# Weight scales from squares on TensorE, merged operand copies, and the low down weights on ScalarE and GpSimd

### What is the reference?

```python
x = x + xattn(layernorm(x), ctx, ctx, Wq, bq, Wk, bk, Wv, bv, Wo, bo)   # softmax(q k^T / sqrt(8)) v, then Wo
def expert_step(acc, w):
    wg, wu, wd = w
    h = silu(x @ wg) * (x @ wu)
    return (acc + h @ wd, None)
x = x + sum_of_experts(layernorm(x))
```

### Which lines change?

- The scale of the weights comes from the largest sum of squares of one column index instead of the largest absolute value: TensorE multiplies each 128-column block of the weights' upper 16 bits, read as bfloat16, by itself (96 matmuls ahead of the first chunk) and the diagonal is taken. There is one scale for all 8 experts, so the second round inside the first chunk and the two-part sum yA are gone, and ScalarE makes yT instead of VectorE.
- The keys of batches 2 and 3 are laid out by GpSimd instead of 24 DMAs; for the later chunks one DMA copies both batches: 12 for keys and 12 for queries of a chunk instead of 24 and 24. The query copies of q_hi start before q_lo is there.
- The low parts of the down weights of experts 1 to 7: ScalarE writes a scaled float32 copy, GpSimd subtracts the high part.
- High part of the later keys on VectorE instead of ScalarE; the layer norm rows of the chunk after next, their transposes and their queries move to earlier units; the order ahead of the first chunk changes; the probabilities of batch 1 have their own tiles.

```diff
-W_TOP = 2.0 ** 13
-H_SCALE = 0.25 / (W_TOP * X_SCALE) ** 2
+W_TOP = 2.0 ** 15
+H_TOP = 2.0 ** 8
+H_SCALE = 0.5 * H_TOP / (W_TOP * X_SCALE) ** 2
...
-        yA = sb("yA", [P, CH])
         yT = sb("yT", [P, CH])
+        wd_scaled = sb("wd_scaled", [P, CH])
...
+        w_top = w32[:, :, :, :].rearrange("p m e f -> p m (e f)").bitcast(BF16)
+
+        def p_part(parts, b, r):
+
+            if b == 1:
+                return (hh, hl)[parts][r][:, :]
+            return (p_hi, p_lo)[parts][:, r, :]
...
-            def query_operand(b):
-                i, n = b % 2, b % CB
-                sp.wait_ge(s_st_ps, R * (b - 2) + R)
-                for r in range(R):
-                    rows = slice(32 * r, 32 * r + 32)
-                    for to, src in ((0, q_hi), (32, q_lo), (64, q_hi)):
-                        sp.dma_start(q_op[i][to:to + 32, r, :].bitcast(F32), src[rows, n, :].bitcast(F32)).then_inc(s_qop[i], 16)
-
-            def key_operand(b):
-                i = b % 2
-                sp.wait_ge(s_st_ps, R * (b - 2) + R)
-                if b == CB:
-                    sp.wait_ge(s_kl, R)
+            def key_operands(c):
+                sp.wait_ge(s_st_ps, R * CB * c)
                 for j in range(J):
                     for a in range(3):
                         rows = slice(32 * a + DH * j, 32 * a + DH * j + DH)
-                        sp.dma_start(k_op[i][rows, :, LK * j:LK * j + LK].bitcast(F32), k_rows[rows, :, b, :].bitcast(F32)).then_inc(s_kop[i], 16)
+                        sp.dma_start(k_op[rows, :, :, LK * j:LK * j + LK].rearrange("p b r k -> p (b r) k").bitcast(F32),
+                                     k_rows[rows, CB * c:CB * c + CB, :, :].rearrange("p b r k -> p (b r) k").bitcast(F32)).then_inc(s_kc, 16)
+
+            def query_operands(c):
+                sp.wait_ge(s_st_ps, R * CB * c)
+                sp.wait_ge(s_qch, c)
+                for r in range(R):
+                    for to in (0, 64):
+                        sp.dma_start(q_op[to:to + 32, :, r, :].bitcast(F32), q_hi[32 * r:32 * r + 32, :, :].bitcast(F32)).then_inc(s_qop, 16)
+                sp.wait_ge(s_qcl, c)
+                for r in range(R):
+                    sp.dma_start(q_op[32:64, :, r, :].bitcast(F32), q_lo[32 * r:32 * r + 32, :, :].bitcast(F32)).then_inc(s_qop, 16)
 
...
             for c in range(1, NC):
-                for b in range(CB * c, CB * c + CB):
-                    key_operand(b)
-                sp.wait_ge(s_qch, c)
-                sp.wait_ge(s_qcl, c)
-                for b in range(CB * c, CB * c + CB):
-                    query_operand(b)
+                if c >= 2:
+                    key_operands(c)
+                query_operands(c)
...
+            def key_operand(b, h):
+                if b >= CB:
+                    pool.wait_ge(s_st_ps, n_exp(b - CB, R - 1))
+                pool.tensor_tensor(k_op[:, b % CB, 2 * h:2 * h + 2, :].rearrange("p r (j k) -> p r j k", j=J),
+                                   k_rows[:, b, 2 * h:2 * h + 2, :].bitcast(F32).unsqueeze(2).to_broadcast([P, 2, J, LK]),
+                                   k_mask[:, :].unsqueeze(1).unsqueeze(3).to_broadcast([P, 2, J, LK]), ALU.mult).then_inc(s_kop[b % CB], 1)
...
+            pool.wait_ge(s_kl, R)
+            for h in range(2):
+                key_operand(CB, h)
             root2(0)
+            for h in range(2):
+                key_operand(CB + 1, h)
...
+            def down_weight_low(e):
+                pool.wait_ge(s_wh, 3 * e + 3)
+                pool.wait_ge(s_wds, e)
+                pool.tensor_tensor(w16[:, 5, e, :], wd_scaled[:, :], w16[:, 2, e, :], ALU.subtract).then_inc(s_wdl, 1)
...
+                    if c == 0 and k > FT and k % FT == 1:
+                        down_weight_low(k // FT)
...
+                        if k == OFF[c][0] + 6:
                             root(4 * c + 8, 4 * c + 12, c + 4)
-                        for t, s in enumerate((13, 14, 19, 20)):
+                        for t, s in enumerate((7, 8, 13, 14)):
                             if k == OFF[c][0] + s:
                                 norm_rows(c + 2, t)
...
-            def key_high(r):
-                act.wait_ge(s_kT_ps, r + 2)
-                nc.scalar.activation(k_rows[0:96, r, CB:B, :], ps[0:96, KR_BANK[r], 0:(B - CB) * LK].rearrange("p (b k) -> p b k", k=LK),
-                                     ACT.Copy, scale=SCALE).then_inc(s_kh, 1)
...
+            query_high(1)
             rows_high(0)
             for j in range(2):
                 values_copy(j)
-            query_high(1)
             act.wait_ge(s_table, 1)
             nc.scalar.activation(silu_c[:, :], half_c[:, :], ACT.Silu).then_inc(s_table, 1)
             rows2(1)
+            act.wait_ge(s_ws, 1)
+            weight_high(0, 0)
+            rows_high(1)
+            for m in range(1, 3):
+                weight_high(m, 0)
             act.wait_ge(s_fac, 1)
-            for m in range(2):
-                weight_high(m, 0)
-            rows_high(1)
-            weight_high(2, 0)
+
+            def down_weight_scaled(e):
+                if e > 1:
+                    act.wait_ge(s_wdl, e - 1)
+                nc.scalar.activation(wd_scaled[:, :], w32[:, 2, e, :], ACT.Copy, scale=wscale[:, 2:3]).then_inc(s_wds, 1)
 
...
+            def y_out(c):
+                act.wait_ge(s_d, (c + 1) * UN)
                 if c > 0:
-                    act.wait_ge(s_yT, c)
-                nc.scalar.activation(yA[:, :], ps[:, Y_BANK, :], ACT.Copy, scale=fac[:, 0, 2:3]).then_inc(s_ya, 1)
+                    act.wait_ge(s_y_ps, c)
+                nc.scalar.activation(yT[:, :], ps[:, Y_BANK, :], ACT.Copy, scale=fac[:, 2:3]).then_inc(s_yT, 1)
...
                             query_high(c + 2)
...
                     if c == 0 and u > 0 and e + 1 < E:
-                        if e + 1 == EA:
-                            act.wait_ge(s_fac, 2)
                         weight_high(u - 1, e + 1)
-                    if k == EA * FT + 2:
-                        first_experts_out(c)
+                    if c == 0 and u == 0 and e > 0:
+                        down_weight_scaled(e)
+                    if c > 0 and k == 2:
+                        y_out(c - 1)
             high(NC * UN - 1)
+            y_out(NC - 1)
...
+            def key_parts(r):
+                keys = ps[:, KR_BANK[r], 0:(B - CB) * LK].rearrange("p (b k) -> p b k", k=LK)
+                dve.wait_ge(s_kT_ps, r + 2)
+                nc.vector.tensor_scalar(k_rows[0:96, CB:B, r, :], keys[0:96], SCALE, None, ALU.mult).then_inc(s_kh, 1)
                 dve.wait_ge(s_kh, r + 1)
-                nc.vector.scalar_tensor_tensor(out=k_rows[64:96, r, CB:B, :],
-                                               in0=ps[64:96, KR_BANK[r], 0:(B - CB) * LK].rearrange("p (b k) -> p b k", k=LK),
-                                               scalar=SCALE, in1=k_rows[64:96, r, CB:B, :].bitcast(F32),
-                                               op0=ALU.mult, op1=ALU.subtract).then_inc(s_kl, 1)
+                nc.vector.scalar_tensor_tensor(out=k_rows[64:96, CB:B, r, :], in0=keys[64:96], scalar=SCALE,
+                                               in1=k_rows[64:96, CB:B, r, :].bitcast(F32), op0=ALU.mult, op1=ALU.subtract).then_inc(s_kl, 1)
...
-            weights_max(2)
             residual(0)
             norm2(0)
-            weights_max(3)
...
+            def weight_norms():
+                dve.wait_ge(s_gr_ps, 1)
+                nc.vector.tensor_tensor(gated[0][:, 0:3 * P].rearrange("p (m f) -> p m f", m=3), ps[:, GRAM_BANK, 0:3 * P].rearrange("p (m f) -> p m f", m=3),
+                                        ident[:, :].unsqueeze(1).to_broadcast([P, 3, P]), ALU.mult).then_inc(s_gd, 1)
+                dve.wait_ge(s_gd, 1)
+                nc.vector.tensor_reduce(wnorm[:, :], gated[0][:, 0:3 * P].rearrange("p (m f) -> p m f", m=3), AX.X, ALU.add).then_inc(s_wn, 1)
+
+            def weight_norms_all():
+                dve.wait_ge(s_wnT_ps, 1)
+                nc.vector.tensor_reduce(wnormd[:, 3:4], ps[0:3, GRAM_BANK, 3 * P:4 * P], AX.X, ALU.max).then_inc(s_wm1, 1)
+                dve.wait_ge(s_wm1, 1)
+                nc.vector.tensor_scalar(wnormd[:, 0:3], ident[0:3, 0:3], wnormd[:, 3:4], None, ALU.mult).then_inc(s_wd, 1)
...
+            def factors():
+                dve.wait_ge(s_wb_ps, 1)
+                nc.vector.tensor_scalar(wnorm[:, :], ps[:, GRAM_BANK, 0:3], 1e-24, 1e24, ALU.max, ALU.min).then_inc(s_wm1, 1)
+                dve.wait_ge(s_wm1, 2)
+                nc.vector.tensor_scalar(wexp[:, :].bitcast(I32), wnorm[:, :].bitcast(I32), 24, 23, ALU.logical_shift_right, ALU.logical_shift_left).then_inc(s_wm1, 1)
+                dve.wait_ge(s_wm1, 3)
+                nc.vector.tensor_scalar(wexp[:, :], wexp[:, :], 2.0 ** 65, None, ALU.mult).then_inc(s_wm1, 1)
+                dve.wait_ge(s_wm1, 4)
+                nc.vector.reciprocal(fac[:, 4:7], wexp[:, :]).then_inc(s_wm1, 1)
```

(169 more changed lines are left out.)

127 lines of the change are left out of this document (39 added, 88 removed).

### What does the profiler show before the change?

How to read it: one execution, slowest core, us unless ns; L and a number is a source line. 1 busy time by engine, 2 the same in 40 slices (tenths; PEclk the granted TensorE clock), 3 DMA queues, 4 the chain that set the end, 5 groups by cost and what they waited for, 6 DMA issues and landing times.

```text
span 381.2 us, 6074 instructions
## 1 busy us (share of the span) xinstructions
PE 334.6 (88%) x1991; PEld 174.2 (46%) x1991; DVE 278.8 (73%) x471; ACT 246.2 (65%) x447; POOL 237.0 (62%) x268
## 2 busy tenths in 40 slices
PE   7878535958978698999999989999999999999994
PEld 7656412424444343445554534445555444444441
DVE  6999642964798687887775866976667777777772
ACT  4787541734979557657977665569776765666661
POOL 8784671521788937644888766357686664666652
PEclk9979685986999989999999999999999999999999
DMA  3992012000000001100000011000000000000000
GB/s 86 328 346 60 11 25 52 16 0 0 2 11 3 10 0 43 41 28 3 3 9 8 5 35 47 4 28 2 2 1 2 1 0 29 0 3 0 0 3 28
DMA packets 16595, 12.13 MB, mean 32 GB/s; under 512 B 5554, under 2 KB 14516, under 8 KB 16564
## 3 DMA queue, kind: packets, MB, share of 16 engines
q1 hardware_dynamic: 16564, 11.74, 10.9%
HBM read 7.74 MB, written 1.05 MB: 23 GB/s over the span
## 4 chain that ended last, share of the span: by engine, by line
PE 47%; POOL 17%; DVE 11%; issue 10%; ACT 8%; SPq 6%; DMA 0%; POOLq 0%; ACTq 0%; DVEq 0%
PE ps L1028 13%; PE ps L1030 13%; PE ps L1029 13%; POOL hl L400 9%; SPq L249 4%; POOL p_lo L311 3%; ACT hh L567 3%; DVE nmax L663 2%; SPq L239 2%; PE ps L864 2%; PE ps L927 2%; POOL xn L296 1%; ACT sg L561 1%; DVE wmaxe L707 1%; POOL rstd L319 1%
## 5 line engine op out<-in xcount | busy, mean ns | idle before, releaser
L400 POOL TENSOR_TENSOR hl<-h,hh 128x512 f16<-128x512 f32 x128 | 148.3, 1160 | 121.2 <-ACT hh L567 120.9
L797 DVE SCALAR_TENSOR_TENSOR gated<-sg,ps 128x512 f32<-128x512 f32 x117 | 80.1, 684 | 47.8 <-ACT sg L561 45.7
L561 ACT ACTIVATE sg<-ps,fac 128x512 f32<-128x512 f32 x117 | 80.0, 684 | 52.4 <-PE ps L1030 52.0
L1028 PE MATMUL ps<-xh,w 128*128 128x512 f16 x256 | 99.6, 389 | 3.2 <-DVE w L712 2.9
L1029 PE MATMUL ps<-xl,w 128*128 128x512 f16 x256 | 99.1, 387 | 0.0
L1030 PE MATMUL ps<-xh,w 128*128 128x512 f16 x256 | 98.7, 386 | 0.0
L801 DVE SCALAR_TENSOR_TENSOR h<-ps,gated 128x512 f32<-128x512 f32 x117 | 80.9, 692 | 12.9 <-DVE gated L797 0.9
L567 ACT CAST hh<-h 128x512 f16<-128x512 f32 x128 | 78.2, 611 | 6.3 <-DVE h L801 4.2
L1028 PE MATMUL ps<-hh,w 128*128 128x512 f16 x128 | 50.0, 391 | 4.4 <-POOL hl L400 3.7
L1029 PE MATMUL ps<-hl,w 128*128 128x512 f16 x128 | 49.5, 387 | 0.0
L1030 PE MATMUL ps<-hh,w 128*128 128x512 f16 x128 | 49.5, 387 | 0.0
(11 more groups left out here) (130 smaller groups left out, 376.7 us busy)
## 6 DMA issues: line engine op xcount, KB each, us to landing
w<-in_L_ffn_Wg SPq DMA_DIRECT2D x4, 512.0 KB, 8.4
w<-in_L_ffn_Wu SPq DMA_DIRECT2D x4, 512.0 KB, 8.7
w<-in_L_ffn_Wd SPq DMA_DIRECT2D x4, 512.0 KB, 9.5
q_op<-q_hi SPq DMA_DIRECT2D x48, 32.0 KB, 1.9
k_op<-k_rows SPq DMA_DIRECT2D x72, 8.0 KB
out_rows<-y_sb SPq DMA_DIRECT2D x4, 256.0 KB, 2.1
x_sb<-in_x SPq DMA_DIRECT2D x3, 256.0 KB, 7.0
q_op<-q_lo SPq DMA_DIRECT2D x24, 32.0 KB, 1.9
```

Of the source, the lines that this page charges most:

```text
L400: pool.tensor_tensor(hl[i % 4][:, :], h32[:, i % 4, :], hh[i % 4][:, :], ALU.subtract).then_inc(s_hl, 1)
L561: nc.scalar.activation(sg[i % 2][:, :], ps[:, u % 2, :], ACT.Tanh, scale=fac[:, g, 0:1]).then_inc(s_sg, 1)
L797: nc.vector.scalar_tensor_tensor(out=gated[i % 2][:, :], in0=sg[i % 2][:, :], scalar=1.0, in1=ps[:, u % 2, :], op0=ALU.add, op1=ALU.mult). ...
L1028: nc.tensor.matmul(dst, w16[:, m, e, cols], hi, start=start, stop=False)
```

### What were the times without the change?

| | |
|---|---|
| time, median of 3 | 380.94 us |
| the profiled execution | 383.26 us, span 381.2 us, mean granted clock 0.948 |
| TensorE busy | 334.6 us (88%) |
| VectorE busy | 278.8 us (73%) |
| ScalarE busy | 246.2 us (65%) |
| GpSimd busy | 237.0 us (62%) |
| first gate matmul | 46.46 us |
| first output of a chunk (yT) | 163.1 us |

### What was predicted before the run?

The prediction saw the time to win in the first chunk's gaps and slow clock, with later chunks at TensorE's pace. Its terms, -8 - 6 - 8 + 5 + 1 - 3 = -19 us, took 381 to about 362 us, range 352 to 372.

### What happened to the run time?

Change in run time: -5.3%.

The changed kernel takes 360.97 us, the median of 4 runs (360.25 to 362.52), against 381.22 us for the kernel before, measured beside it. The ratio is 0.9468, with a 95% interval of 0.9418 to 0.9518: 20.3 us less.

A forecast was written before the change was run, and what follows sets the result against it.

The forecast's parts named there:

- the wait for the query operands: At the first chunk's first scores matmul: a 10.4 us wait behind queued key and query copies, about 8 us of it to go.
- the earlier layer norm rows: Layer norm rows at earlier units: they take away a TensorE wait of 3.1 us, counted as -3 us.
- the charge for the low down weights: First chunk: GpSimd gains 7 subtractions, ScalarE 7 copies, VectorE loses 7 low weight parts; 5 us charged for GpSimd's waits.
- The place: The first chunk, 46 to 163 us: 117 us against the second chunk's 73 us, so 44 us of excess.
- The second weight scale: Inside the first chunk, TensorE busy 6.8 of 10 us at clock 0.67; with one scale about 6 us go.
- The slow clock: First chunk: TensorE's 91.6 us against 71.0 read as mostly half-speed matmuls; fewer gaps to save 8 us.
- Ahead of the first chunk: Before 46 us: maxima leave VectorE, but 96 small matmuls join TensorE's order and need the last weights; plus 1 us.
- the way to a slower kernel that the forecast named: GpSimd and ScalarE limit the first chunk, its start 6 us or more late: 383 us; chance of slower 0.04.

### Why was the prediction right, and where its terms missed?

**What the time was made of.** The main cause of the 20 us is that two costs in the first chunk, in each of which TensorE stops and then runs matmuls at the 1.2 GHz level, are gone: the wait for the query operands of batch 2, and the second round of weight maxima. With both put back into the changed kernel it took 378.9 us instead of 361.0, that is 17.9 us of the 20 (16.0 us by ratios to the kernel before). With the second maxima alone put back it took 369.6 us, with the operand wait alone 369.2 us. Neither is clearly the larger one, and they add up. The 2 to 4 us that are left agree with the earlier layer norm rows (3 to 4.5 us) less the charge for the low down weights (0 to 2 us); these were not put back together with the two.

**The place was right.** The forecast read the first chunk, 117 us for work that takes 73 us in the second chunk, as the only place with time to win. The first output of a chunk moved from 163.1 to 143.1 us, and from there to the last one it is 213.2 us before and 212.8 us after.

**The wait for the query operands: its cause was only half named, and its size is near the forecast's only with the slow clock inside.** The forecast put the 10.4 us wait down to 24 key copies and 24 query copies on one queue, and counted 8 us of it, since GpSimd starts the first low part late anyway. That limit showed: in the changed kernel the first down product waits 2.55 us for it at 56 us. But with the copies alone put back the kernel took only 363.7 us, because the changed order also has the keys ready at 28 us instead of 35. Only with the copies held until 33.7 us as well did TensorE wait 12.2 us and the kernel take 369.2 us. The copies alone are worth about 3 us; the two together are worth 6.5 to 8 us, slow clock included. The forecast also put GpSimd's work on these keys at nothing: it takes 4.1 us ahead of the first chunk, and without it the first gate matmul came at 45.0 and 44.4 us instead of 46.4. The 6.5 to 8 us are net of that.

**The second weight scale: mis-sized.** The forecast gave 6 us. The second maxima put back cost 8.6 us, 9.7 us by ratios, with their slow clock. That is more than the 7 us of the 4 reductions on VectorE. In that run TensorE stands for 4.1 us behind a 3x3 product; VectorE comes to its operand only after the low part of a weight tile, which waits for ScalarE; ScalarE and VectorE then stand idle until TensorE has made the next unit at half speed (4.7 us). From 70 to 80 us no engine was busy for more than 5.9 us, at a clock of 0.71. The shares of the reductions and of the stops were not measured apart.

**The slow clock: counted as a term of its own, from a reading that was too wide.** The forecast took 8 us for it, and TensorE's busy time in the first chunk did fall by 7.2 us (91.6 to 84.4). But it read the 20.5 us by which TensorE's busy time in the first chunk exceeded that in the second as mostly matmuls at half speed, and they are not: 37 of its 128x512 float16 matmuls ran slow, one starting every 0.43 us instead of every 0.215, which is about 8 us. The rest is largely more matmuls, 504 records against 454. In the changed kernel 8 ran slow, about 6 us less. With both costs put back 23 did, so 14 of the 37 do not come back with these two; of the 37, 4 stood at the start of the chunk and 6 behind the wait for the layer norm row. In the runs with a cost put back the clock comes with the stop: gaps and clock are priced together there, at 16 to 18 us where the forecast had 8 + 6 + 8 = 22 us.

**The low down weights on ScalarE and GpSimd: mis-sized.** The forecast charged 5 us for them. With these parts back on VectorE the kernel took 359.0 us, 2.0 us less (1.2 us by ratios, not beyond the measurement). So the charge is 0 to 2 us. GpSimd does end waits in the middle of the chunk, and each of its 7 subtractions took 1.41 us on average instead of the 1.1 us assumed, but with them back VectorE's low weight parts took 24.9 us instead of 18.7.

**The earlier layer norm rows: right.** The forecast gave them 3 us, from a wait of TensorE of 3.1 us for the last row. With the late rows put back the wait was there again, 3.9 us, and the kernel took 364.0 us, 3.1 us more (4.5 us by ratios).

**Ahead of the first chunk.** The forecast added 1 us for the 96 small matmuls and the late weights. The first gate matmul stands at 46.41 us, where it was at 46.46, so that stage as a whole became neither longer nor shorter. Each group of 8 square matmuls took about 0.6 us of TensorE. The squares were not tried by themselves. So the way to a slower kernel that the forecast named, a late start and a first chunk that GpSimd and ScalarE hold up as long as before, did not come: TensorE's idle time in that chunk fell from 25.4 to 12.6 us.

The forecast of 362 us thus came out within 1 us partly by luck, with errors that cancel: 22 us for the two costs and the clock was 4 to 6 us too much, and the charges for the low weights and for the stage ahead of the first chunk were 4 to 6 us too much together.

### What carries over to other kernels?

Compare a stage with the same stage later in the kernel: the difference in length, idle time and granted clock says how much there is to win before any term is counted. A tiny product that sits in TensorE's order and whose operand stands behind other work of VectorE can stop three engines: here TensorE stood for 4.1 us behind a 3x3 product and ran the next 11 large matmuls at half speed, for which VectorE waited 4.7 us and ScalarE 5.5 us. When a queue's end is late, look at when it began as well as at how long it is: here the separate copies alone cost about 3 us, and 3 to 5.5 us more when they also began 5.5 us later.

### What did the runs show of the hardware?

One DMA issue on the queue of SyncE takes about the same for a copy of 8 KB, 0.75 us, and of 64 KB, 0.65 us: 24 key copies took 18.12 us, and 8 query copies of 64 KB, twice the former size, 5.23 us; two copies of the former 32 KB took 1.22 us. Merging two copies into one saves nearly a whole issue.

The same subtraction of 128x512 on GpSimd takes 1.16 us beside VectorE's products that read one input from PSUM. It takes 1.6 us when it starts while VectorE forms the low part of a weight tile, an instruction with two inputs from SBUF (8 of 9 cases; the ninth began 0.12 us before the end of that instruction and took 1.16 us); one that runs already when VectorE's instruction starts keeps its 1.16 us, and then VectorE's instruction grows, from 0.74 to as much as 1.56 us (17 of them, mean 1104 ns). Timeline of the changed kernel from 75 to 92 us:

```profile
75.55 1.16 POOL L416 TENSOR_TENSOR hl<-h,hh 128x512 f16<-128x512 f32 x1
75.82 1.43 DVE L723 SCALAR_TENSOR_TENSOR w<-w,wscale 128x512 f16<-128x512 f32 x1 [0.65 <-ACT w L519]
...
85.50 1.15 POOL L416 TENSOR_TENSOR hl<-h,hh 128x512 f16<-128x512 f32 x1 [0.37 <-ACT hh L582]
86.08 1.12 DVE L723 SCALAR_TENSOR_TENSOR w<-w,wscale 128x512 f16<-128x512 f32 x1 [0.73 <-ACT w L519]
...
86.61 1.61 POOL L412 TENSOR_TENSOR w<-wd_scaled,w 128x512 f16<-128x512 f32 x1
...
88.18 1.16 POOL L317 TENSOR_TENSOR p_lo<-prob,p_hi 128x512 f16<-128x512 f32 x1
```

VectorE's instruction ends 0.54 to 0.55 us after the GpSimd instruction that it met: at 77.25 us after 76.71, and at 87.20 after 86.65. In these rows, then, the second looks to wait for the first rather than to share with it.

The Trainium skill, "GPSIMD Engine Reference", section "Specifications", says that GpSimd's access to SBUF is shared with VectorE and contends with VectorE instructions that have two SBUF inputs. The trace agrees: VectorE's L723 has two, and of two instructions that overlap the one that starts second is longer. Moving work from VectorE to GpSimd therefore frees less than its length.

The clock fell with the long stops. In the run with both the late operand copies and the second maxima put back it was 0.73 from 46 to 60 us, 0.70 from 60 to 70, 0.99 from 70 to 80, 0.67 from 80 to 90 and 1.00 from 90 to 100 us; in the changed kernel, which has no wait of TensorE above 2.7 us there, it was 0.88 from 46 to 60 us and 1.00 from 60 to 143 us. A short stop does not always bring it down: behind the same wait of 2.6 us of the first down product 8 large matmuls ran at half speed in the changed kernel, and none in the run with the low down weights back on VectorE, at a clock of 1.00.
